# Moving TensorE's waits for the dense convolution's input tiles into the middle of product groups

## The diff under test

At the start of a half image the PE waited for both halves of both input tiles. Now, apart from the very first half image (where it still waits there for the first planes of tile 0), it waits for tile 1 between the ninth and the tenth matmul of the half image's first product, and for tile 0 of the *next* half image between the ninth and the tenth matmul of the fifth product of the second group. The waits for the whole first half image in the third product (`i == 2`) stay. Nothing else differs.

```diff
         def image(b, more):
             for h in range(2):
                 start = isinstance(b, int) and b == 0 and h == 0
-                for c in range(CT):
-
-                    pe.wait_ge(u_low[c], 1 if start else (b * 2 + h + 1) * HALVES)
+                if start:
+                    pe.wait_ge(u_low[0], 1)
                 for c in range(CT):
                     g = h * CT + c
                     for i, k in enumerate(ORDER):
...
                         acc = slot_bank(g, i)[:, 0:N3]
                         n = 0
                         for ci in range(CT):
+
+                            if ci == 1 and c == 0 and i == 0:
+                                pe.wait_ge(u_low[1], 1 if start else (b * 2 + h + 1) * HALVES)
+                            if ci == 1 and c == 1 and i == 4 and (more or h == 0):
+                                pe.wait_ge(u_low[0], (b * 2 + h + 2) * HALVES)
                             for dx in range(3):
                                 for zw, zx in ((0, 0), (0, 1), (1, 0)):
                                     last = nc.tensor.matmul(
```

## The computation

```python
x = x + L(_gn(x))        # x: [16, 256, 56, 56] fp32; _gn: group norm, 32 groups, no affine
# L:
rep = silu(bn(conv(x, w3, pad=1)) + bn(conv(x, w1, pad=0)))       # dense 3x3 and 1x1, 256 -> 256
y = rep + conv(x, dw7, 3, groups=256) + conv(x, dwk, 3, groups=256)  # depthwise 7x7, twice
return silu(bn(y))
```

## The kernel as it stood

| | before |
|---|---|
| time, median of 3 | 1706.42 us (1701.96 to 1706.93) |
| profiled execution, its time | 1700.74 us |
| its span | 1698.9 us |
| mean granted clock | 0.995 |
| PE busy | 1636.0 us (96%) |
| DVE busy | 1519.8 us (89%) |
| ACT busy | 886.1 us (52%) |
| chain that ended last | PE 87%, DMA 5%, DVE 4%, ACT 1%, issue 1% |

### Its profile

How to read it: one execution, slowest core, us unless ns; L and a number is a source line. 1 busy time by engine, 2 the same in 40 slices (tenths; PEclk the granted TensorE clock), 3 DMA queues, 4 the chain that set the end, 5 groups by cost and what they waited for, 6 DMA issues and landing times.

```text
span 1698.9 us, 31581 instructions
## 1 busy us (share of the span) xinstructions
PE 1636.0 (96%) x13193; PEld 1130.4 (67%) x13193; DVE 1519.8 (89%) x2429; ACT 886.1 (52%) x958; POOL 175.6 (10%) x177
## 2 busy tenths in 40 slices
PE   4999999999989999999999999999999999999997
PEld 4999999999975555555555555555555555555554
DVE  7887888899889999999999999999999999999984
ACT  4666876677765444444444444454444444444432
POOL 1433333335320000000000000000000000000000
PEclk9999999999999999999999999999999999999999
DMA  9999999999764554544554454454454455454433
GB/s 238 250 298 297 317 297 293 306 304 281 214 221 165 201 192 154 198 166 154 187 209 161 177 187 153 170 204 183 162 201 155 154 200 202 154 188 176 153 142 124
DMA packets 133313, 347.68 MB, mean 205 GB/s; under 512 B 24731, under 2 KB 91315, under 8 KB 133171
## 3 DMA queue, kind: packets, MB, share of 16 engines
q1 hardware_dynamic: 133170, 345.67, 61.7%
HBM read 242.60 MB, written 103.04 MB: 203 GB/s over the span
## 4 chain that ended last, share of the span: by engine, by line
PE 87%; DMA 5%; DVE 4%; ACT 1%; issue 1%; SPq 1%; POOL 0%; DVEq 0%; ACTq 0%
PE pair L1173 34%; PE bank L1173 34%; PE bank L547 11%; PE pair L525 8%; DMA depthwise_out<-high 4%; DVE high L772 1%; ACT high L622 1%; DMA low<-in_x 1%; SPq L375 0%; DVE bn L727 0%; DVE high L1310 0%; POOL mid L334 0%; PE bank L502 0%; ACT low L670 0%; PE bank L507 0%
## 5 line engine op out<-in xcount | busy, mean ns | idle before, releaser
L1173 PE MATMUL bank<-high,low 128*128 128x392 f16 x3456 | 592.9, 331 | 6.9 <-issue 3.9
L1173 PE MATMUL pair<-high,low 128*128 128x392 f16 x3456 | 591.2, 331 | 5.3 <-issue 4.2
L1173 PEld LDWEIGHTS bank<-high,low 128*128 128x128 f16 x3456 | 335.5, 97 | 256.3 <-issue 14.3
L1173 PEld LDWEIGHTS pair<-high,low 128*128 128x128 f16 x3456 | 335.0, 97 | 253.9 <-issue 11.5
L547 PE MATMUL bank<-high 120*128 120x168 f16 (+3 forms) x4608 | 307.1, 220 | 13.1 <-issue 6.1
L547 PEld LDWEIGHTS bank<-high 120*128 120x128 f16 (+1 forms) x4608 | 301.3, 98 | 16.8 <-issue 6.6
L1223 ACT ACTIVATE high<-high,bias,scale 128x1568 f32<-128x1568 f32 x63 | 106.8, 1695 | 387.1 <-DVE high L1354 387.1
L772 DVE TENSOR_TENSOR high<-pair,high 120x1024 f16<-120x1024 f32 x192 | 234.2, 1220 | 44.4 <-ACT high L622 43.5
L622 ACT CAST high<-pair 120x1024 f16<-120x1024 f32 x192 | 194.1, 1011 | 96.6 <-PE pair L525 96.4
L525 PE MATMUL pair<-perm,mid 128*120 128x128 f32 (+1 forms) x1536 | 210.1, 281 | 13.0 <-DVE high L772 10.0
L1188 ACT CAST high<-high 128x1218 f16<-128x1218 f32 x128 | 154.6, 1207 | 77.5 <-DVE high L1303 53.0
(11 more groups left out here) (121 smaller groups left out, 1064.1 us busy)
## 6 DMA issues: line engine op xcount, KB each, us to landing
low<-in_x SPq DMA_DIRECT2D x64, 784.0 KB, 15.7
depthwise_out<-high SPq DMA_DIRECT2D x32, 1568.0 KB, 14.1
high<-depthwise_out SPq DMA_DIRECT2D x64, 784.0 KB, 7.2
high<-in_x SPq DMA_DIRECT2D x64, 784.0 KB, 8.6
out<-high SPq DMA_DIRECT2D x63, 784.0 KB, 3.9
high<-band_vectors SPq DMA_DIRECT2D x64, 450.0 KB, 10.3
low<-in_x SPq DMA_DIRECT2D x16, 1624.0 KB, 7.8
mid<-in_x SPq DMA_DIRECT2D x16, 1624.0 KB, 7.8
```

Of the source, the lines that this page charges most:

```text
L1173: last = nc.tensor.matmul(acc, wt[k][:, zw, ci, dx, c * P:(c + 1) * P], U[h][:, zx, ci, k, :, dx:dx + W], start=(n == 0), stop=(n == 9 * C ...
```

## Expected

The prediction took TensorE to bound the dense stage. Removing 31 border breaks of 0.42 us gives 13.0 us off, 1706.4 - 13.0 = 1693.4 us, range 1689 to 1699.

## Measured

The kernel now needs 0.8% less time.

| | before | after |
|---|---|---|
| time, median of 6 runs each, taken together | 1706.99 us | 1694.40 us |
| ratio, 95% interval | | 0.992 [0.9894, 0.9946] |
| span of the profiled execution | 1698.9 us | 1692.0 us |
| PE busy | 1636.0 us (96%) | 1632.8 us (96%) |
| mean granted clock | 0.995 | 0.995 |

The forecast was 13.0 us less and 1693.4 us.

A forecast was written before the change was run, and what follows sets the result against it.

The forecast's parts named there:

- The size, 0.42 us a border: At each of 31 half-image borders: 0.26 us idle, then 36 matmuls taking 6.21 us instead of 6.05.
- Reading "issue" as a real wait: The border break is a wait for data: VectorE's tile 1 subtraction ends at 1029.16, the array restarts at 1029.25.
- The slack: After a border, VectorE finishes tile 1 1.2 us before it is asked for; idle falls from 0.85 to about 0.43.
- A wait inside an accumulation group is free when satisfied: Both moved waits, now in the middle of products, should find their semaphores already raised and cost nothing.
- the rival by which the kernel would have become slower: Waits inside accumulation groups break the matmul stream even when satisfied, adding 31 x 0.42, about 1719 us; chance slower 0.04.
- the opening gives nothing: The opening of the dense stage is tied to VectorE through a later wait, so nothing is gained there.

## Afterwards

### Why the prediction was right

**The main cause.** In the dense stage (from about 510 us to the end) the array, TensorE, is the bound. At each of the 31 borders between half images it waited for VectorE's last subtraction on input tile 1 and lost 0.42 us. Asking for that tile nine matmuls (1.5 us) later takes the wait off the path. Measured 1706.99 to 1694.40 us, 12.6 us less; forecast 13.0 us less, to 1693.4. Its agreement within 0.4 us is in part luck, as the interval of the measured ratio, 0.9894 to 0.9946, spans 9 to 18 us. Three runs isolate the cause. With tile 1's wait moved alone the kernel took 1692.36 us against 1704.89, while with tile 0's wait moved alone it took 1703.48, ratio 0.9991 with 1 inside the interval. With every wait left in place but VectorE doing that subtraction ahead of its 1.78 us residual addition, the kernel took 1691.09 us and all breaks were gone. What mattered was when the data were needed against when they were ready, and not how many waits stood together: one wait fewer at the border made 0.03 us of the 0.42.

**The size, 0.42 us a border.** The prediction added 0.16 us to the 0.26 us of idle time, and said that the 36 matmuls after the break took 6.21 us instead of 6.05. The sum is right, but these matmuls were not slower. PE's timeline of the kernel before, in a window that ends at 1045 us, has them begin at 1029.25 and the next ones at 1035.30, 6.05 us on:

```profile
1029.25 6.21 PE L1173 MATMUL bank<-high,low 128*128 128x392 f16 x36 [0.26 <-issue]
1035.30 9.91 PE L1173 MATMUL pair<-high,low 128*128 128x392 f16 x58
```

The 0.16 us belong to the break. Idle time is counted from the end of the last matmul, but in a stream the next one starts 0.16 us ahead of that end. The Trainium skill, Perfetto Trace Analysis, section on the Tensor Engine instruction, states that a matmul's start is that of its data prefetch and its end is estimated; the trace agrees in so far as records of 0.33 us start 0.168 us apart, and so overlap. From the start of the third product to the start of the last two, the dense stage took 1162.73 us before. It took 1149.61 us with tile 1's wait moved alone, and 1149.60 us both with the subtraction put earlier and with the change under the old opening (the very first product waiting for both tiles at its begin). That is 13.1 us less, against the forecast 13.0.

**Reading "issue" as a real wait.** The profile named no releaser for the 0.26 us. The prediction went by the times: VectorE's subtraction ended at 1029.16 and the array restarted at 1029.25. With tile 0's wait away from the border the idle time stood there still, 31 times and 0.22 us each, and the profile put it down to that very subtraction. The break was 0.03 us shorter there (0.9 us in all). So much of it came from that stacked wait, which the prediction had put inside the data wait.

**The slack.** VectorE was forecast to be done 1.2 us ahead of the tenth matmul and to idle 0.43 us before the first pair of products instead of 0.85. The trace after shows both (ready at 1029.93, the tenth matmul at 1031.11; idle 0.43). It had time enough, so the gain did not turn into another wait.

**A wait inside an accumulation group is free when satisfied.** This was the rival by which the kernel would have become slower, about 1719 us. It did not come about: the stretches of 72 matmuls that hold both new waits took 12.10 us, 168 ns each, as those without.

**The step that missed: "the opening gives nothing".** The prediction argued that the start of the dense stage is tied to VectorE by a later wait. The third product's start is indeed so tied: it came 0.14 us behind the end of VectorE's subtraction before (521.13) and 0.15 us after (524.90). But the opening was not neutral in the profiled execution, as the prediction left the clock out. The first two products were done sooner, and the array then idled 3.62 us before the third. The granted clock fell to 0.5 (1.2 GHz), and the next 72 matmuls took 14.78 us instead of 12.26, on the path. The dense stage so shortened by 10.6 us, 2.5 us short of the 13.1. It is no fixed price: with tile 1's wait moved alone, which has the same opening, the half clock fell into the first product (7.87 us for 36 matmuls instead of 6.21), and the wait ahead of the third product, 1.96 us, hid it. Under the change with the old opening the stretch was 1149.60 us and the kernel took 1686.64 us, with a ratio to before of 0.9904 against 0.992 and overlapping intervals. How often the new opening costs these 2.5 us was not settled; they are well under the spread of the timed runs (1687.85 to 1697.89 us).

**The range.** 1689 to 1699 us held the median, and was about as wide as the runs' own spread. The traces put that spread ahead of the dense stage: its third product began at 519.60 to 529.75 us in the six of them, though what precedes it is almost the same program, while three kernels agree within 0.01 us from there on. For the runs without a trace this is not shown.

### What to carry to other kernels

When the bounding engine shows a short regular gap with no releaser named, compare its restart with the ends of what its waits stand for. If one ends 0.1 us earlier in every period, suspect a data wait, and test it by moving one wait or the producer alone. Then either ask for the data at the first instruction that reads them (here nine matmuls on, 1.5 us more time against a loss of 0.42 us), or make the producer's order follow the consumer's need (here the subtraction ahead of the residual addition): both took 13.1 us off the dense stage wherever its path kept the full clock. Count the cost of a gap in a pipelined stream from start to start, not by the idle time alone.

### What the runs showed of the hardware

- The array came out of 3.62 us of idle time at a granted clock of 0.5, and about 5 us of matmuls ran at it, some 17 of them. Another kernel with the same opening had been idle for 2.14 us, began its first product at 510.38 at full clock and fell to 0.5 at about 511.4, while it was running; some 12 matmuls ran at it. So the stretch fell on the path in one and was hidden in the other. The Trainium skill, TensorE: Matmul & The Clock Gate, Part 1, states that the number of cold (half-clock) matmuls varies from run to run of the same kernel; 17 against 12 fits that, though these are two kernels.
- A satisfied semaphore wait in front of a matmul, in the middle of an accumulation group or three of them at its begin, cost nothing visible: 72 matmuls in 12.10 us either way. Where the data came late, a break with two input waits was 0.03 us longer than one with a single input wait (1162.73 against 1161.81 us over 31 breaks).
- A 392-column matmul at full clock starts every 168 ns. The Trainium skill, TensorE: Matmul & The Clock Gate, Part 1, "Wait — 56ns, not 53.3ns?", has the columns at 2.4 GHz plus about 2.5 ns; an estimate by that page is 392/2.4 + 2.5 = 165.8 ns. The trace has 2.2 ns more, and the measurement decides.
